# An equivariant graph network in one kernel: the L2 message stage laid out anew, and the attribute loads of L0 and L1 issued from two engines

## The edit

In `unit_pass` SyncE loads the first two of a unit's four attribute tiles and ScalarE the other two (`load_half`), each after one read of both addresses. ScalarE's half for unit g + 4 stands ahead of its hidden activation of unit g + 3.

In `message_phase`:

- The gathered rows and the sum of both are 160 columns instead of 224; the 64 repeated columns are left out, and the cross product takes its shifted operands in two instructions each (one of 256 and one of 128 elements). Its result is written behind the row itself, in `m`.
- A tile's products are three instructions instead of four, in another order of columns, and the linear layer's three matmuls are all 256 columns wide (they were 256, 224 and 224).
- The layers' normalised rows are turned two tiles at once, so two transposes of 128 columns stand where four of 64 stood. The second tile of each pair lands in partitions 64 to 127, with weights of 128 rows to match; the SiLU behind it is two instructions of 256 columns instead of one of 512.
- The results are copied by three ScalarE instructions instead of two; the final vector add writes its transposed form to a tile of its own, which is stored.

```diff
@@ -503,18 +503,21 @@
             if not isinstance(value, int) or value > 0:
                 engine.wait_ge(sem, value)
+        def load_half(engine, kind, g, m, h):
+
+            reached(engine, s["hid_ready"], g - RUN + 1)
+            engine.sem_inc(T["past"], 1)
+            _, tiles = nc.values_load_multi_w_load_instructions(T["unit_tile"][0:1, bass.ds(g * STREAMS + 2 * h, 2)], engines=[kind], min_val=0, max_val=S.tiles - 1)
+            for q, t in enumerate(tiles):
+                engine.dma_start(at[m][h * K:(h + 1) * K, q * P:(q + 1) * P],
+                                 attrT[bass.ds(t, 1), :, :].rearrange("o k e -> (o k) e")).then_inc(loaded[m], 16)
+
         with nc.Block() as block:
             @block.sync
             def _(sp):
                 def load(g, i, m):
-                    reached(sp, s["hid_ready"], g - RUN + 1)
-                    sp.sem_inc(T["past"], 1)
-                    for j in range(STREAMS):
-                        t = sp.value_load(T["unit_tile"][0:1, bass.ds(g * STREAMS + j, 1)], min_val=0, max_val=S.tiles - 1)
-                        h, q = j // 2, j % 2
-                        sp.dma_start(at[m][h * K:(h + 1) * K, q * P:(q + 1) * P],
-                                     attrT[bass.ds(t, 1), :, :].rearrange("o k e -> (o k) e")).then_inc(loaded[m], 16)
+                    load_half(sp, mybir.EngineType.SP, g, m, 0)
                 def store(g, i, m):
                     sp.wait_ge(s["acc_ready"], g + 1)
...
@@ -630,11 +633,14 @@
                     nc.scalar.activation(mi[m][:, :], T["unit_src"][:, bass.ds(g * STREAMS, STREAMS)], ACT.Copy).then_inc(s["index_ready"], 1)
                 for g in range(RUN):
                     index(g, 0, g)
+                for g in range(RUN):
+                    load_half(act, mybir.EngineType.Activation, g, g, 1)
                 for g in range(3):
                     hidden(g, g % 2)
                 with act.Fori(0, n // RUN - 1) as i:
                     for m in range(RUN):
                         g = i * RUN + m
+                        load_half(act, mybir.EngineType.Activation, g + RUN, m, 1)
                         hidden(g + 3, (m + 3) % 2)
                         index(g + RUN, i + 1, m)
...
-        Gs = [sb(f"Gs{b}", [P, TG, WIDE]) for b in range(2)]
-        Gd = [sb(f"Gd{b}", [P, TG, WIDE]) for b in range(2)]
-        m = [sb(f"m{b}", [P, TG, WIDE]) for b in range(2)]
-        dc = [sb(f"dc{b}", [P, TG, 4 * NV]) for b in range(2)]
+        Gs = [sb(f"Gs{b}", [P, TG, FEAT]) for b in range(2)]
+        Gd = [sb(f"Gd{b}", [P, TG, FEAT]) for b in range(2)]
...
-
-        parts = [(P, 0, 256), (P, 32, 256), (R_ - 2 * P + 1, 32, 256)]
+        loads = 12
+
...
                         dve.wait_ge(s["r_ready"], products)
-                    done = c.mark(nc.vector.tensor_tensor(m[b][:, :, :], Gs[b][:, :, :], Gd[b][:, :, :], ALU.add))
-                    v = m[b][:, :, NS:WIDE]
+                    done = c.mark(nc.vector.tensor_tensor(m[b][:, :, 0:FEAT], Gs[b][:, :, :], Gd[b][:, :, :], ALU.add))
+                    v = m[b][:, :, NS:FEAT]
...
+
+                    def two(x):
+                        return x.rearrange("p t (k c) -> p t k c", c=NV)
+
+                    def y2(k, n=2):
+                        return y5[b][:, :, k:k + n].unsqueeze(3).to_broadcast([P, TG, n, NV])
                     yield
                     done()
                     first = c.mark(nc.vector.tensor_tensor(three(t1[:, :, :]), three(v[:, :, 0:96]), yb(0), ALU.mult))
                     yield
-                    turned_v = c.mark(nc.vector.tensor_tensor(three(t2[:, :, :]), three(v[:, :, 2 * NV:5 * NV]), yb(1), ALU.mult))
+                    nc.vector.tensor_tensor(two(t2[:, :, 0:NV]), two(v[:, :, 2 * NV:3 * NV]), y2(1, 1), ALU.mult)
+                    turned_v = c.mark(nc.vector.tensor_tensor(two(t2[:, :, NV:3 * NV]), two(v[:, :, 0:2 * NV]), y2(2), ALU.mult))
                     yield
                     first()
                     done = c.mark(nc.vector.tensor_tensor(t3[:, :, 0:NV], t1[:, :, 0:NV], t1[:, :, NV:2 * NV], ALU.add))
                     yield
                     done()
-                    done = c.mark(nc.vector.tensor_tensor(dc[b][:, :, 0:NV], t3[:, :, 0:NV], t1[:, :, 2 * NV:3 * NV], ALU.add))
+                    done = c.mark(nc.vector.tensor_tensor(m[b][:, :, FEAT + 3 * NV:FEAT + 4 * NV], t3[:, :, 0:NV], t1[:, :, 2 * NV:3 * NV], ALU.add))
                     yield
                     done()
-                    done = c.mark(nc.vector.tensor_tensor(three(t1[:, :, :]), three(v[:, :, NV:4 * NV]), yb(2), ALU.mult))
+                    nc.vector.tensor_tensor(two(t1[:, :, 0:2 * NV]), two(v[:, :, NV:3 * NV]), y2(2), ALU.mult)
+                    done = c.mark(nc.vector.tensor_tensor(two(t1[:, :, 2 * NV:3 * NV]), two(v[:, :, 0:NV]), y2(1, 1), ALU.mult))
                     yield
                     turned_v()
                     done()
-                    c.link(nc.vector.tensor_tensor(dc[b][:, :, NV:4 * NV], t1[:, :, :], t2[:, :, :], ALU.subtract))
+                    c.link(nc.vector.tensor_tensor(m[b][:, :, FEAT:FEAT + 3 * NV], t1[:, :, :], t2[:, :, :], ALU.subtract))
...
-                    nc.vector.tensor_tensor(R[q][:, 0:2 * NS].rearrange("p (m c) -> p m c", c=NS), w[:, 0:2 * NS].rearrange("p (m c) -> p m c", c=NS),
+                    nc.vector.tensor_tensor(R[q][:, 192:320].rearrange("p (m c) -> p m c", c=NS), w[:, 0:2 * NS].rearrange("p (m c) -> p m c", c=NS),
                                             m[b][:, t, 0:NS].unsqueeze(1).to_broadcast([P, 2, NS]), ALU.mult)
                     yield
-                    nc.vector.tensor_tensor(R[q][:, 128:160], w[:, 128:160], dc[b][:, t, 0:NV], ALU.mult)
+                    nc.vector.tensor_tensor(R[q][:, 320:352], w[:, 128:160], m[b][:, t, FEAT + 3 * NV:FEAT + 4 * NV], ALU.mult)
                     yield
-                    nc.vector.tensor_tensor(R[q][:, 160:256].rearrange("p (k c) -> p k c", c=NV), w[:, 160:192].unsqueeze(1).to_broadcast([P, 3, NV]),
-                                            dc[b][:, t, NV:4 * NV].rearrange("p (k c) -> p k c", c=NV), ALU.mult)
-                    yield
-                    nc.vector.tensor_tensor(R[q][:, 256:352].rearrange("p (k c) -> p k c", c=NV), w[:, 192:224].unsqueeze(1).to_broadcast([P, 3, NV]),
-                                            m[b][:, t, NS:FEAT].rearrange("p (k c) -> p k c", c=NV), ALU.mult).then_inc(s["r_ready"], 1)
+                    nc.vector.tensor_tensor(R[q][:, 0:192].rearrange("p (k m c) -> p m k c", m=2, c=NV), w[:, 160:224].rearrange("p (m c) -> p m c", c=NV).unsqueeze(2).to_broadcast([P, 2, 3, NV]),
+                                            m[b][:, t, NS:FEAT + 3 * NV].rearrange("p (m k c) -> p m k c", m=2, c=NV), ALU.mult).then_inc(s["r_ready"], 1)
...
                     yield
-                    turned_u = c.mark(nc.vector.tensor_tensor(t3[:, :, :].rearrange("p t (c k) -> p t c k", k=3), U[b][:, :, 0:NV].unsqueeze(3).to_broadcast([P, TG, NV, 3]),
-                                                              turned[b][:, :, 0:3].unsqueeze(2).to_broadcast([P, TG, NV, 3]), ALU.mult))
+                    turned_u = c.mark(nc.vector.tensor_tensor(three(t3[:, :, :]), U[b][:, :, 96:128].unsqueeze(2).to_broadcast([P, TG, 3, NV]),
+                                                              turned[b][:, :, 0:3].unsqueeze(3).to_broadcast([P, TG, 3, NV]), ALU.mult))
...
                     yield
                     done()
-                    done = c.mark(nc.vector.tensor_tensor(sm[:, :, :], th[b][:, :, :], U[b][:, :, 32:96], ALU.mult))
+                    done = c.mark(nc.vector.tensor_tensor(sm[:, :, :], th[b][:, :, :], U[b][:, :, 128:192], ALU.mult))
...
                     done()
-                    nc.vector.tensor_tensor(U[b][:, :, 160:256], U[b][:, :, 160:256], t3[:, :, :], ALU.add).then_inc(s["v_ready"], 1)
...
                 def hidden(i, b, n):
                     act.wait_ge(s["tr_ready"], 2 * (i * 2 + b) + n + 1)
-                    nc.scalar.activation(hT[n + n * b][0:H, :], TB[0:H, :], ACT.Silu, scale=gb[:, 2 * n:2 * n + 1], bias=gb[:, 2 * n + 1:2 * n + 2]).then_inc(s["hid_done"], 1)
+                    for r in range(2):
+                        rows = slice(r * H, (r + 1) * H)
...
-                    nc.scalar.activation(U[b][:, t, :], UB[q][:, 0:256], ACT.Copy).then_inc(s["u_copied"], 1)
+                    nc.scalar.activation(th[b][:, t, :], UB[q][:, 128:192], ACT.Tanh, scale=0.5)
+                    nc.scalar.activation(VV[b][:, t, 0:NS], UB[q][:, 192:256], ACT.Copy)
+                    nc.scalar.activation(U[b][:, t, :], UB[q][:, 0:192], ACT.Copy).then_inc(s["u_copied"], 1)
...
                     for t in range(lo, hi):
-                        x, w = (hT[0], w2) if t < TG else (at[after[1]], w1)
```

(123 more changed lines are left out.)

2 lines of the change are left out of this document (removed).

## What the kernel has to compute

```python
    def _L0_gnn_ref(node_features, node_attr, edge_src, edge_dst, edge_attr, edge_scalars, lin1_ws, lin1_wv, fc_w1, fc_w2, sc_ws, sc_wv, lin2_ws, lin2_wv):
        ...
        N, E = (2500, 40000)
            ...
            hid = jax.nn.silu(edge_scalars @ fc_w1 * _inv(R))
            w = hid @ fc_w2 * _inv(FC_HID)
            w1, w2, w3, w4, w5 = jnp.split(w, [64, 128, 160, 192], axis=-1)
            es = h_s[edge_src]
            ev = h_v[edge_src]
            e0 = edge_attr[:, :1]
            e1 = edge_attr[:, 1:4]
            m_s1 = w1 * es * e0
            ...
    def _L2_gnn_ref(node_input, node_attr, edge_vec, edge_scalars, edge_src, edge_dst, ...):
        ...
        N, E = (625, 10000)
        ...
            ms = src_s[edge_src] + dst_s[edge_dst]
            mv = src_v[edge_src] + dst_v[edge_dst]
            h = jax.nn.silu(_ln(edge_scalars @ rw1 + rb1, rg1, rbe1))
            h = jax.nn.silu(_ln(h @ rw2 + rb2, rg2, rbe2))
            w = h @ rw3 + roff
            rhat = edge_vec * jax.lax.rsqrt(jnp.sum(jnp.square(edge_vec), -1, keepdims=True) + 1e-12)
            Y1 = SQ3 * rhat
            w1, w2, w3, w4, w5 = jnp.split(w, [C0, 2 * C0, 2 * C0 + C1, 2 * C0 + 2 * C1], axis=1)
            o0a = w1 * ms
            o0b = w4 * (jnp.einsum('eud,ed->eu', mv, Y1) / SQ3)
            o1a = (w2 * ms)[:, :, None] * Y1[:, None, :]
            o1b = w3[:, :, None] * mv
            o1c = w5[:, :, None] * (jnp.cross(mv, Y1[:, None, :]) / SQ2)
            ds = jnp.concatenate([o0a, o0b], axis=1)
            dv = jnp.concatenate([o1a, o1b, o1c], axis=1)
            ls, lv = _eq_lin(ds, dv, lin_ws, lin_bs, lin_wv)
            e = ls.shape[0]
            alpha = ls[:, :H * A].reshape(e, H, A)
            vs = ls[:, H * A:].reshape(e, H, H0)
            vv = lv.reshape(e, H, H1, 3)
            a = jnp.einsum('ehk,hk->eh', _smooth_leaky(alpha), alpha_dot)
            ...
    h = jnp.maximum(_layernorm(x, axis=-1), 0.0)
    x = x + _L0_gnn_ref(h, ...)
    h = jnp.maximum(_layernorm(x, axis=-1), 0.0)
    x = x + _L1_gnn_ref(h, ...)
    h = jnp.maximum(_layernorm(x, axis=-1), 0.0)
    x = x + _L2_gnn_ref(h, ...)
    h = jnp.maximum(_layernorm(x, axis=-1), 0.0)
    x = x + _L3_gnn_ref(h, ...)
    return x
```

## The kernel as it stood

| | |
|---|---|
| time, median of 3 runs | 11077.48 us (11076.84 to 11084.53) |
| the profiled execution | 11078.93 us, span 11077.2 us |
| busy share of the span | PE 61%, PEld 40%, DVE 61%, ACT 28%, POOL 53% |
| mean granted TensorE clock | 0.726 |
| L0 edge pass | about 200 to 1700 us |
| L1 edge pass | about 1950 to 3400 us |
| L2 messages | about 3950 to 6750 us |
| L3 edge pass | about 8650 us to the end |

### Its profile

How to read it: one execution, slowest core, us unless ns; L and a number is a source line. 1 busy time by engine, 2 the same in 40 slices (tenths; PEclk the granted TensorE clock), 3 DMA queues, 4 the chain that set the end, 5 groups by cost and what they waited for, 6 DMA issues and landing times. The chain is left out here.

```text
span 11077.2 us, 193953 instructions
## 1 busy us (share of the span) xinstructions
PE 6723.7 (61%) x42486; PEld 4380.7 (40%) x42486; DVE 6737.7 (61%) x20836; ACT 3130.7 (28%) x10411; POOL 5879.5 (53%) x5392
## 2 busy tenths in 40 slices
PE   5666663666662377878787881122556666666664
PEld 2433432444442167777777770000222222222222
DVE  3566663455553378888888882444326666666664
ACT  1000001100000034444444440000115555555553
POOL 2666663466663056666656660000308888888883
PEclk6777776566665589999999995555557777777776
DMA  2444444233335433333333331344337878787886
GB/s 63 122 122 122 122 125 126 75 103 103 104 103 96 41 96 103 103 102 103 104 102 103 104 102 40 113 131 131 40 114 141 144 143 144 142 144 142 144 143 155
DMA packets 1104345, 1234.73 MB, mean 111 GB/s; under 512 B 336129, under 2 KB 914012, under 8 KB 1103910
## 3 DMA queue, kind: packets, MB, share of 16 engines
q0 software_dynamic: 341248, 698.20, 31.1%
q1 hardware_dynamic: 561638, 430.32, 13.9%
q10 hardware_dynamic: 201408, 105.67, 3.5%
HBM read 769.58 MB, written 467.24 MB: 112 GB/s over the span
## 5 line engine op out<-in xcount | busy, mean ns | idle before, releaser
L947 PE MATMUL psum<-L3e_prod,L3e_S 128*128 128x480 f32 x1616 | 1166.7, 842 | 931.3 <-ACT L3e_msg L909 886.7
L793 POOL DMA_INDIRECT agg<-L3e_msg,L3e_idx x808 | 1310.1, 1621 | 246.3 <-issue 215.2
L1252 POOL DMA_INDIRECT msg_Gs<-table_s,msg_mi x808 | 802.7, 993 | 1170.6 <-DMA msg_y<-direction 985.2
L547 POOL DMA_INDIRECT L0u_G<-table_short,L0u_mi x912 | 902.2, 989 | 705.2 <-ACT L0u_mi L630 373.0
L547 POOL DMA_INDIRECT L1u_G<-table_short,L1u_mi x912 | 872.5, 957 | 590.9 <-issue 260.7
L1512 PE MATMUL psum<-msg_wl,msg_RT 128*128 128x256 f32 (+2 forms) x4848 | 1137.4, 371 | 1.3 <-ACT msg_RT L1418 1.2
L784 POOL DMA_INDIRECT L3e_G<-table,L3e_mi x808 | 805.7, 997 | 519.9 <-DVE L3e_mi L815 271.3
L1253 POOL DMA_INDIRECT msg_Gd<-table_d,msg_mi x808 | 866.7, 1073 | 273.6 <-issue 273.6
L947 PEld LDWEIGHTS psum<-L3e_prod,L3e_S 128*128 128x128 f32 x1616 | 388.2, 273 | 1418.0 <-issue 1212.8
L1512 PEld LDWEIGHTS psum<-msg_wl,msg_RT 128*128 128x128 f32 (+1 forms) x4848 | 911.6, 197 | 71.0 <-ACT msg_RT L1418 12.6
L909 ACT ACTIVATE L3e_msg<-psum 128x480 f32<-128x480 f32 x808 | 457.5, 566 | 1131.6 <-DMA agg<-L3e_msg,L3e_idx 1111.3
(11 more groups left out here) (423 smaller groups left out, 16608.8 us busy)
## 6 DMA issues: line engine op xcount, KB each, us to landing
partial<-L0u_acc SPq DMA_DIRECT2D x228, 320.0 KB, 2.3
values<-msg_U ACTq DMA_DIRECT2D x202, 320.0 KB
L3e_row<-in_src_row SPq DMA_DIRECT2D x202, 256.0 KB
partial_count<-L1u_acc SPq DMA_DIRECT2D x228, 226.0 KB, 2.3
att_V<-values ACTq DMA_DIRECT2D x456, 80.0 KB, 1.9
att_V<-values SPq DMA_DIRECT2D x456, 80.0 KB, 1.9
L0u_at<-in_tile SPq DMA_DIRECT2D x912, 32.0 KB
msg_at<-in_attr SPq DMA_DIRECT2D x202, 130.0 KB
```

What stands on the lines that cost most here:

```text
L547: pool.indirect_dma_start(G[m][:, j, :], None, table, bass.IndirectOffsetOnAxis(mi[m][:, j:j + 1], 0)).then_inc(gathered[m], 16)
L793: pool.indirect_dma_start(agg[t], bass.IndirectOffsetOnAxis(idx[b][:, t:t + 1], 0), msg[t][:, :], None, compute_op=ALU.add).then_inc(added ...
L947: nc.tensor.matmul(AGG[t % 2][:, 0:msg_w], Sk[b][:, t, :], prod[t][:, :], start=True, stop=True).then_inc(s["agg_ready"], 1)
L1252: pool.indirect_dma_start(Gs[b][:, t, :], None, table_s, bass.IndirectOffsetOnAxis(mi[b][:, t:t + 1], 0)).then_inc(gathered[b], 16)
```

## Timing with the edit

Change in run time: -3.1%.

The changed kernel takes 10735.06 us (median of 4 runs, 10731.14 to 10739.75) against 11078.81 us for the kernel before (4 runs): ratio 0.9689, 95% interval 0.9672 to 0.9706, 344 us less. The profiled execution took 10731.14 us, its span is 10729.4 us, its mean granted clock 0.741.

What follows compares the result with a forecast made beforehand. SyncE was taken to bound the L0 and L1 edge passes, with GpSimd next. Gains of 258 and 121 us there plus 20 in L2 messages make 399, less 14 for new waits: 10,692 us, range 10,570 to 10,850.

Steps and rivals of the forecast that it cites:

- The limit of L0 and L1: L0 and L1 edge passes: SyncE's address reads, loads and store set 6.43 and 5.73 us a unit; gain 258 and 121 us.
- The next limit: L0 and L1 edge passes: GpSimd's four gathers, 5.1 and 5.0 us, make a unit 5.3 and 5.2 us.
- the 0.2 us between groups: L0 and L1 edge passes: 0.2 us added to each unit between GpSimd's groups of four gathers.
- the feared delay: Edge passes: ScalarE's issues delay hidden activation and gather indices, 0.5 us a unit; with slower linears 11,386 us; slower 0.08.
- The message stage: L2 messages: 20 us shorter over 202 steps, 60 either way.
- the relief of TensorE: L2 messages: turning two tiles at once relieves TensorE, but much becomes waiting; it already waits 0.50 us for VectorE's product.
- the linear's columns: L2 messages: each linear, 1.36 us for 704 columns, gets 768, about 0.1 us more.
- VectorE's added work: L2 messages: VectorE saves and pays mostly where it has slack; no separate size given.
- the 14 us taken back for new waits: Whole kernel: 14 us subtracted from the 399 us gain for new waits.

## Looking back

### Why the edge passes' gain was forecast rightly and the message stage's loss was not

**The limit of L0 and L1: right.** The forecast was that SyncE, with four address reads, four load issues (4.41 us) and a store, set 6.43 and 5.73 us a unit. This is the main cause of the result: with only this part changed the kernel took 10636.6 us against 11075.2, 439 us less, and TensorE's wait for the attributes in L0 fell from 513.6 to 13.7 us. It needs the second engine: with paired reads but all four loads on SyncE the kernel took 11111.1 us, and SyncE's instructions left one pause above 0.3 us in 400 us, where the kernel before left none and the changed kernel 76. Half the issues moved is what counts; with the reads paired alone the two passes were 46 us shorter than before, with ScalarE's share 426. TensorE's clock isn't the cause: in L1 it was granted 0.67 in the changed kernel and 0.63 with the loads alone, and the pass took 1178.9 us in both.

**The next limit: right, and a little too dear.** GpSimd's four gathers were named as the floor, 5.1 and 5.0 us, with 0.2 us between groups: 5.3 and 5.2 us. The passes came to 1190.4 / 228 = 5.22 and 1178.9 / 228 = 5.17 us. They gained 286 and 140 us where 258 and 121 were forecast. Of the 47 us between them, about half is the pace before, read from mid-stretches at 6.43 and 5.73 us a unit where the whole passes took 1476.2 / 228 = 6.47 and 1319.0 / 228 = 5.79. The other half is the pace after. In L0 the 0.2 us between groups of four hardly exists: from 600 to 1000 us a unit took 5.14 us and its gathers 4 x (0.98 + 0.30) = 5.12. In L1 the gathers took 0.98 us and not 0.95, which hid the same error.

**ScalarE in order: the feared delay did not come.** Its address reads and issues stand ahead of the hidden activation. In the changed kernel that activation still waited for TensorE, 436.2 us of the 500 from 800 to 1300 us. TensorE's weight loads waited for it 32.1 us, which they had not before, but GpSimd, which sets the pace, waited for its indices 5.2 us.

**The message stage: the step that failed.** It was forecast 20 us shorter, with 60 either way, and became 111 us longer (2791.9 to 2902.9), 0.55 us a step. The forecast took the relief of TensorE mostly for waiting, priced the linear's columns at 0.1 us each and called VectorE's added work slack. It had no term for ScalarE's second SiLU. Three costs, of which it saw one, sit where the next engine waits:

- The SiLU was one of 64x512, 775 ns. Two of 64x256 take 560 ns each, 1.14 us end to end. From the two lengths, an instruction costs 345 ns plus 0.84 ns a column, and it is the 345 that was bought twice. ScalarE works in order, so its copy for the last linear came later and that linear waited (0.29 us in the timeline). The wait of TensorE's weight load for this copy grew by 0.18 us a step. With one SiLU over 128 partitions, 565 ns, in a kernel that leaves out the layer's rows of ones, the stage was 64 us shorter and that wait gone; with four transposes and one 64x512 SiLU as before, 41 us shorter. The Trainium skill, "ScalarE: Activation LUTs", section "What ACT_TABLE_LOAD costs", gives 186 ns plus 0.833 ns a column and about 93 ns for each pointer operand; this SiLU has two, scale and bias, so an estimate by that page is 585 ns for 256 columns and 798 for 512. The traces agree within 25 ns.
- The linear's 64 added columns made it 1.46 us instead of 1.36, as forecast. With 704 columns again the stage was 27 us shorter, 0.13 us a step for four linears: about a third of their added time, so the rest was slack. The same code differs by up to 13 us between two traces in this stage, so this share is rough.
- The last vector add writes every third element and takes 683 ns instead of 559. It stands ahead of tile 3's product, for which TensorE already waited; the forecast saw that wait but took VectorE's added work to be in slack. It was never undone by itself. With all three undone the stage was 115 us shorter and back at its old length. By subtraction the add has 47 us of this; 25 us are its own time, the rest wasn't separated.

What the forecast counted on in return was not on the path: transposes, the narrow vector add and narrow rows. VectorE was busy 814 us instead of 861 between 4000 and 5000 us, and its wait for ScalarE's squares grew from 48.5 to 98.4 us. GpSimd's wait for the next step's loads grew from 985.2 to 1154.4 us.

**The node tables and the attention stage** were not in the sum. The narrower tables gave 21.5 us; with the loads alone changed this stage took 195.8 us, as before. The attention sums took 14 us less whenever ScalarE shared the loads (705.5 us with the loads alone, 720.7 with all on SyncE), though their code is the same; that stays unexplained.

The total came within 43 us in part by luck, since misses offset each other. The messages were 131 us longer than forecast. Against that the edge passes were 47 us shorter, the tables and the attention stage gave 35 us that no term had, and the 14 us taken back for new waits were not needed. That leaves 35 us; the rest of the 43 are small differences elsewhere and between single traces and medians.

### What to carry to other kernels

Where a ring of loads waits, look at the issuing engine's own sequence, address reads and register work included: if it fills the period, a second queue on an idle engine pays until the next engine is full, and that floor can be read beforehand as count times (busy plus issue). A layout that saves TensorE work may split an instruction on the engine behind it; price each instruction's fixed part, and put the second one on more partitions instead of in a second instruction. Follow each engine in order up to the instruction that the next one waits for before calling added work slack.

### What the hardware showed that was not expected

Reading two addresses at once saved little on SyncE, and only past the first read of a unit. There one address took 267 ns in the mean over L0 and two took 474 ns. The first read of each unit is longer, 494 ns for one address and 861 ns for two, so that a unit's four reads took 1296 ns and its two paired ones 1336 ns. In the changed kernel, where each unit has one paired read on SyncE, it took 892 ns in the mean. SyncE had slack there, and why the first read is longer wasn't tried.
